# Eight-core attention and feed-forward layer: first work reordered, weight split by row halves, transposed input of self-attention doubled

**Profiler page.** One profiled execution on the slowest core, in us unless ns is written; L12 is line 12 of the kernel. 1 busy time (PEld: TensorE's weight loads), 2 busy tenths in 40 slices (PEclk: granted clock), 3 DMA queues, 4 the chain that ended last, 5 costly groups with the idle time before them and its releaser, 6 DMA issues.

```text
span 182.3 us, 4388 instructions; the slowest of 8 cores (177.5 to 182.3 us)
## 1 busy us (share of the span) xinstructions
PE 161.9 (89%) x1771; PEld 111.8 (61%) x1772; DVE 110.5 (61%) x309; ACT 75.9 (42%) x182; POOL 31.2 (17%) x46
## 2 busy tenths in 40 slices
PE   5978779669999999999999999999989999888763
PEld 1334535435477767868688688886668975664321
DVE  1855602975283979999638443740338919756992
ACT  2021523541455555758634573352213344326431
POOL 2050000500051402335100000000600050011560
PEclk9999999985999999999999999999999999999999
DMA  5899999985800000000598025024203510000001
GB/s 131 204 196 188 218 276 262 239 221 157 314 5 2 0 6 1 0 4 0 164 277 320 3 69 165 4 110 74 53 4 119 97 27 2 0 5 0 0 2 58
DMA packets 14603, 18.12 MB, mean 99 GB/s; under 512 B 5579, under 2 KB 9939, under 8 KB 14582
## 3 DMA queue, kind: packets, MB, share of 16 engines
q1 hardware_dynamic: 14582, 17.84, 36.6%
HBM read 16.45 MB, written 1.32 MB: 97 GB/s over the span
## 4 chain that ended last, share of the span: by engine, by line
PE 59%; DVE 15%; issue 6%; SPq 6%; DMA 6%; ACT 5%; POOL 0%; DVEq 0%
PE bank L1173 10%; PE bank L1156 8%; PE bank L1227 7%; PE bank L1304 7%; DMA w_ipa<-in_W_ipa 6%; PE bank L1189 5%; PE bank L1220 5%; PE bank L1202 4%; PE bank L1140 3%; PE bank L1114 2%; PE bank L1333 2%; SPq L328 2%; DVE lg L899 2%; DVE hs L955 2%; DVE c_u L829 2%
## 5 line engine op out<-in xcount | busy, mean ns | idle before, releaser
L508 ACT ACTIVATE kT<-bank 128x504 f32<-128x504 f32 x16 | 9.4, 589 | 19.0 <-PE bank L1156 18.8
L1387 PE MATMUL bank<-fcrow,ones 128*128 128x512 bf16 x52 | 13.9, 417 | 2.1 <-POOL fcrow L462 2.1
L531 ACT ACTIVATE pr<-bank,negmax 128x252 f32<-128x252 f32 x32 | 14.6, 465 | 0.0
L515 ACT ACTIVATE v<-bank 128x512 f32<-128x512 f32 (+1 forms) x16 | 9.6, 598 | 11.3 <-PE bank L1173 11.3
L803 DVE TENSOR_SCALAR pr<-pr,rinv 128x252 f32<-128x252 f32 x32 | 13.2, 454 | 0.6
L809 DVE COPY oT<-bank 128x128 f32<-128x128 f32 x16 | 4.6, 287 | 13.6 <-PE bank L1220 13.6
L1220 PEld LDWEIGHTS bank<-pT,v 128*64 128x64 f32 x256 | 8.8, 137 | 5.2 <-issue 3.6
L426 POOL TENSOR_TENSOR w_q<-w_raw,w_unit 128x1024 bf16<-128x1024 f32 x4 | 7.7, 1920 | 20.9 <-DVE w_raw L853 20.9
L1387 PEld LDWEIGHTS bank<-fcrow,ones 128*128 128x128 bf16 x52 | 5.2, 105 | 9.8 <-issue 3.7
L1189 PE MATMUL bank<-kT,qT 64*64 64x256 f32 x128 | 9.6, 420 | 1.6 <-issue 1.0
L442 POOL TENSOR_TENSOR rstd<-var,minus_half 128x1 f32<-128x1 f32 x3 | 1.7, 555 | 54.3 <-DVE var L701 44.4
(11 more groups left out here) (163 smaller groups left out, 369.1 us busy)
## 6 DMA issues: line engine op xcount, KB each, us to landing
w_ipa<-in_W_ipa SPq DMA_DIRECT2D x4, 384.0 KB, 11.7
ctx_raw<-in_ctxT SPq DMA_DIRECT2D x2, 512.0 KB, 9.6
a_wk<-in_Wk SPq DMA_DIRECT2D x2, 512.0 KB, 9.2
a_wq<-in_Wq SPq DMA_DIRECT2D x2, 512.0 KB, 11.1
a_wv<-in_Wv SPq DMA_DIRECT2D x2, 512.0 KB, 11.3
a_wo<-in_Wo SPq DMA_DIRECT2D x1, 1024.0 KB, 14.2
w_raw<-in_w_fc SPq DMA_DIRECT2D x1, 1024.0 KB, 7.6
w_raw<-in_w_proj SPq DMA_DIRECT2D x1, 1024.0 KB, 9.7
```

Source lines behind the costliest of these rows:

```text
L515: act.activation(v[j // G % 2][0:m, j % G, :], v_bank[0:m, :], ACT.Copy).then_inc(S["v_done"], 1)
L531: m = act.activation(pr[q][:, b, 0:ORG], s_view[q][:, b, 0:ORG], ACT.Exp, bias=negmax[q][:, 0, b:b + 1], accum_out=sums[q][:, 0, b:b + 1])
L1387: pe.matmul(spare[:], ones[:], fcrow[:, 0:512], start=True, stop=True)
```

**Timings so far.**

| what | value |
|---|---|
| timed runs | 185.38 us median of 3 (183.37 to 188.49) |
| profiled execution, its own time | 184.13 us |
| span of the slowest core (core 6); of all cores | 182.3 us; 177.5 to 182.3 us |
| mean granted TensorE clock, core 6; core 4 | 0.981; 1.000 |
| TensorE matmul busy | 161.9 us, 89% of the span |
| VectorE, ScalarE, GpSimd busy | 61%, 42%, 17% |
| share of TensorE in the chain that ended last | 59% |

**Computes.**

```python
# x (32, 64, 256), ctx (32, 256, 192): the last 4 context rows are image tokens
def block1(x, ctx):                       # cross-attention, 16 heads of 64, rank-32 additions to Wq, Wk, Wv, Wo
    q = x @ Wq + lora_q(x)
    k = ctx[:, :252] @ Wk + lora_k(ctx[:, :252]);  v = ctx[:, :252] @ Wv + lora_v(ctx[:, :252])
    o = attention(q, k, v) + attention(q, ctx[:, 252:] @ Wk_ipa, ctx[:, 252:] @ Wv_ipa)
    return o @ Wo + bo + lora_o(o)
def block2(x):                            # causal self-attention, 16 heads, relative term from R = x @ Wr + br
    Q, K, V = x @ Wq2 + bq, x @ Wk2, x @ Wv2
    logits = Q @ K.T / 8 + causal_mask + einsum('bhtn,ntp->bhtp', R, shifted(b_nd))
    return softmax(logits) @ V @ Wproj + bproj
def block3(x):                            # inputs and weights rounded to shared-exponent blocks of 32
    h = gelu(einsum('bsk,nk->bsn', quant(x), quant(w_fc)) + b_fc)
    return einsum('bsk,nk->bsn', quant(h), quant(w_proj)) + b_proj
x = x + block1(layernorm(x), ctx_768);  x = x + block2(layernorm(x));  x = x + block3(layernorm(x))
```

**Patch.** The rounding and the remainder of the weights go by row halves (`k`, 128 rows each) for both halves of the key columns, and for the values in the rounding and in VectorE's remainder. The keys of step 3 move ahead of the image products, and the rank-32 products ahead of the first scores; values 2 and 3 and the last query products leave step 0. VectorE and ScalarE lists follow the new order, and the four unread matmuls ahead of the first keys go away. In self-attention `bxnT` gets one buffer for each tile, `b_xnT(1)` comes between the two halves of the first tile's values, and the end of the stage is put in another order. Cut to its core:

```diff
-        bxnT = sb("bxnT", [P, DK, P])
+        bxnT = [sb(f"bxnT{t}", [P, DK, P]) for t in range(TILES)]
...
             def weight_high(key, h, hi, w, ready):
-                act.wait_ge(S["lora_merged"], nth(key, 2 * h + 1))
-                act.activation(hi[:, :, cols], w[:, :, cols], ACT.Copy).then_inc(S[ready], 1)
+                for k in range(2):
+                    act.wait_ge(S["lora_merged"], nth(key, 2 * h + k))
+                    act.activation(hi[:, k, cols], w[:, k, cols], ACT.Copy).then_inc(S[ready], 1)
...
             key_copy(2)
+            key_copy(3)
             image_copy(0)
             value_copy(0)
             image_keys_copy(0)
+            weight_high("v", 1, wv_hi, a_wv, "wv_hi_ready")
             value_copy(1)
             exps(0)
-            weight_high("v", 1, wv_hi, a_wv, "wv_hi_ready")
+            value_copy(2)
             exps(1)
-            value_copy(2)
             weight_high("k", 1, wk_hi, a_wk, "wk_hi_ready")
...
             bpt_copy(1, 0)
+            bpt_copy(1, 1)
             b_second_output(0)
-            bpt_copy(1, 1)
             b_second_output(1)
...
             def keys_low(h):
-                dve.wait_ge(S["wk_hi_ready"], h + 1)
-                dve.tensor_tensor(wk_lo[:, :, cols], a_wk[:, :, cols], wk_hi[:, :, cols].bitcast(F32), ALU.subtract).then_inc(S["wk_split"], 1)
+                for k in range(2):
+                    dve.wait_ge(S["wk_hi_ready"], 2 * h + k + 1)
+                    dve.tensor_tensor(wk_lo[:, k, cols], a_wk[:, k, cols], wk_hi[:, k, cols].bitcast(F32), ALU.subtract).then_inc(S["wk_split"], 1)
...
             def bxnT_copy(t):
                 dve.wait_ge(S["bxnT_full"], t + 1)
-                wait(dve, S["bv_full"], 2 * t)
-                dve.tensor_copy(bxnT[:], ...)
+                dve.tensor_copy(bxnT[t][:], ...)
...
             merge("k", 1)
+            keys_low(0)
             xnT_copy()
-            keys_low(0)
...
             values_low()
-            maxima(0)
             merge("v", 2)
             merge("v", 3)
+            maxima(0)
+            merge("k", 2)
+            merge("k", 3)
             maxima(1)
             norm(0)
-            merge("k", 2)
-            merge("k", 3)
             keys_low(1)
...
             lora_product("v", 1)
-            pe.wait_ge(S["wk_hi_ready"], 1)
-            keep_busy(4, ipa_bank)
             keys(0)
             keys(1)
             queries(0)
             keys(2)
+            keys(3)
             image_products(0)
             values(0)
             image_keys(0)
-            scores(0)
-            values(1)
             lora_product("v", 2)
             lora_product("v", 3)
             lora_product("k", 2)
             lora_product("k", 3)
+            scores(0)
+            values(1)
+            values(2)
+            lora_product("q", 2)
+            lora_product("q", 3)
+            values(3)
...
             b_values(0, 0)
+            b_xnT(1)
             b_values(0, 1)
-            b_xnT(1)
...
             b_project(0, 0)
+            b_project(0, 1)
             b_transposes(1, 0)
-            b_project(0, 1)
+            b_transposes(1, 1)
             b_pvs(1, (0,))
-            b_transposes(1, 1)
+            b_pvs(1, (1,))
             b_project(1, 0)
-            b_pvs(1, (1,))
             b_project(1, 1)
```

More of the change, by code:

```diff
@@ L346, in _ @@
             sp.dma_start(factors["o"][:], d["lora_o"]).then_inc(S["ld_lora_o"], 16)
-            sp.wait_ge(S["wk_split"], 2)
-            sp.wait_ge(S["wv_split"], 2)
+            sp.wait_ge(S["wk_split"], 4)
+            sp.wait_ge(S["wv_split"], 3)
             sp.wait_ge(S["lora_full"], nth("q", 3))
@@ L407, in values_low @@
                 cols = slice(HALF, 2 * HALF)
-                pool.wait_ge(S["wv_hi_ready"], 2)
-                pool.wait_ge(S["wv_split"], 1)
+                pool.wait_ge(S["wv_hi_ready"], 4)
+                pool.wait_ge(S["wv_split"], 2)
                 pool.tensor_tensor(wv_lo[:, :, cols], a_wv[:, :, cols], wv_hi[:, :, cols].bitcast(F32), ALU.subtract).then_inc(S["wv_split"], 1)
@@ L614, in _ @@
             image_keys_copy(0)
+            weight_high("v", 1, wv_hi, a_wv, "wv_hi_ready")
             value_copy(1)
             exps(0)
-            weight_high("v", 1, wv_hi, a_wv, "wv_hi_ready")
+            value_copy(2)
             exps(1)
-            value_copy(2)
             weight_high("k", 1, wk_hi, a_wk, "wk_hi_ready")
             for i in range(STEPS):
-                if i + 3 < STEPS:
+                if 0 < i < STEPS - 3:
                     key_copy(i + 3)
@@ L774, in keys_low @@
                 cols = slice(h * HALF, (h + 1) * HALF)
-                dve.wait_ge(S["wk_hi_ready"], h + 1)
-                dve.tensor_tensor(wk_lo[:, :, cols], a_wk[:, :, cols], wk_hi[:, :, cols].bitcast(F32), ALU.subtract).then_inc(S["wk_split"], 1)
+                for k in range(2):
+                    dve.wait_ge(S["wk_hi_ready"], 2 * h + k + 1)
+                    dve.tensor_tensor(wk_lo[:, k, cols], a_wk[:, k, cols], wk_hi[:, k, cols].bitcast(F32), ALU.subtract).then_inc(S["wk_split"], 1)
             def values_low():
-                dve.wait_ge(S["wv_hi_ready"], 1)
-                dve.tensor_tensor(wv_lo[:, :, 0:HALF], a_wv[:, :, 0:HALF], wv_hi[:, :, 0:HALF].bitcast(F32), ALU.subtract).then_inc(S["wv_split"], 1)
+                for k in range(2):
+                    dve.wait_ge(S["wv_hi_ready"], k + 1)
+                    dve.tensor_tensor(wv_lo[:, k, 0:HALF], a_wv[:, k, 0:HALF], wv_hi[:, k, 0:HALF].bitcast(F32), ALU.subtract).then_inc(S["wv_split"], 1)
             def maxima(i):
@@ L866, in bxnT_copy @@
                 dve.wait_ge(S["bxnT_full"], t + 1)
-                wait(dve, S["bv_full"], 2 * t)
-                dve.tensor_copy(bxnT[:], b_xnT_bank[t][:, 0:D].rearrange("p (k n) -> p k n", n=P)).then_inc(S["bxnT_done"], 1)
+                dve.tensor_copy(bxnT[t][:], b_xnT_bank[t][:, 0:D].rearrange("p (k n) -> p k n", n=P)).then_inc(S["bxnT_done"], 1)
             def r_copy(t):
@@ L1145, in keys @@
                 if i == 0 or i == G:
-                    pe.wait_ge(S["wk_split"], n + 1)
+                    pe.wait_ge(S["wk_split"], 2 * n + 2)
                 if h == 0:
@@ L1162, in values @@
                 if j == 0 or j == G:
-                    pe.wait_ge(S["wv_split"], n + 1)
+                    pe.wait_ge(S["wv_split"], n + 2)
                     pe.wait_ge(S["lora_merged"], nth("k", 1))
@@ L1280, in b_coefficients @@
                     for k in range(DK):
-                        m = pe.matmul(b_r_bank[t][:, g * P:(g + 1) * P], b_wr[:, k, g * P:(g + 1) * P], bxnT[:, k, :], start=(k == 0), stop=(k == DK - 1))
+                        m = pe.matmul(b_r_bank[t][:, g * P:(g + 1) * P], b_wr[:, k, g * P:(g + 1) * P], bxnT[t][:, k, :], start=(k == 0), stop=(k == DK - 1))
                 m.then_inc(S["r_full"], 1)
@@ L1296, in b_relative, with by_head @@
                             m.then_inc(S["z_full"], 1)
-            def by_head(dst, w, h):
+            def by_head(dst, w, t, h):
                 for n in range(2 * G):
@@ L1303, in by_head @@
                         for b in range(TB):
-                            m = pe.matmul(dst[b * T:(b + 1) * T, n * T:(n + 1) * T], w[:, k, col:col + DH], bxnT[:, k, b * T:(b + 1) * T],
+                            m = pe.matmul(dst[b * T:(b + 1) * T, n * T:(n + 1) * T], w[:, k, col:col + DH], bxnT[t][:, k, b * T:(b + 1) * T],
                                           start=(k == 0), stop=(k == DK - 1))
@@ L1312, in b_queries @@
                     pe.wait_ge(S["bq_done"], 1)
-                by_head(b_q_bank[t][h], b_wq, h).then_inc(S["bq_full"], 1)
+                by_head(b_q_bank[t][h], b_wq, t, h).then_inc(S["bq_full"], 1)
             def b_keys(t, h):
@@ L1322, in b_keys @@
                     pe.wait_ge(S["z_done"], 2)
-                by_head(b_k_bank[t][h], b_wk, h).then_inc(S["bk_full"], 1)
+                by_head(b_k_bank[t][h], b_wk, t, h).then_inc(S["bk_full"], 1)
             def b_values(t, h):
@@ L1332, in b_values @@
                 for k in range(DK):
-                    m = pe.matmul(b_v_bank[t][h][:], bxnT[:, k, :], b_wv[:, k, h * 512:(h + 1) * 512], start=(k == 0), stop=(k == DK - 1))
+                    m = pe.matmul(b_v_bank[t][h][:], bxnT[t][:, k, :], b_wv[:, k, h * 512:(h + 1) * 512], start=(k == 0), stop=(k == DK - 1))
                 m.then_inc(S["bv_full"], 1)
```

**Effect.** Change in run time: -3.4%.

The changed kernel takes 179.08 us (median of 5 runs, 177.31 to 194.18) against 185.38 us, a ratio of 0.9658 (95% interval 0.9603 to 0.9713). Put beside the kernel before a second time, it took 180.17 us against 184.19 us, a ratio of 0.9792 (0.9715 to 0.9868), which leaves open whether the gain is over 2%. Ratios and median spans are taken over the fast runs alone: left out are runs in which four of the eight cores were over 1% slower than the other four at a lower clock, or which lay over 1.5% above the fastest of their kernel. The time is that of the slowest of eight cores, which wanders by some us from run to run; the median span of a core is steadier: 174.7 us (24 spans) in the first comparison, 175.0 us (32 spans) against 179.9 us (48 spans) in the second.

What follows compares the result with a forecast made beforehand. TensorE, with nearly no gap from about 48 to 130 us, was taken to set the pace. The sum was 185.4 - 4 (start) - 1.5 (clock) - 2 (self-attention and its end) = 178 us, range 174.5 to 181.8.

Steps and rivals of the forecast that it cites:

- The start: Cross-attention's first work: the fifth block of values, at 40.14 us before, should start near 36 us, about 4 us earlier.
- One premise: TensorE has nearly no gap from about 48 to 130 us, so a gain before that stretch reaches the end.
- Keys of step 3 in the gap before the image products: In TensorE's 1.69 us wait for a load: 1.35 us of matmuls at full clock go in, taken out of step 0.
- The clock: TensorE's granted clock, 0.60 from 40 to 48 us: fewer gaps spare some cores the dip, about 1.5 us for the slowest.
- Self-attention: Self-attention and its end: 0.5 us from the second transposed input's copy and about 1.5 us at the end.
- the doubled input: In self-attention, the 0.44 us copy of the second transposed input moves under the matmuls of the values: 0.5 us.
- the order of the end: Last projection: second values product and copy leave the place between its halves, first projection is done earlier: about 1.5 us.
- The counter-case: Without four unread matmuls, the clock falls near 15 us, stays low until 36 us, costs 10 us: time near 188 us.

**Why the prediction came near in the sum, and where its steps missed.**

**The main cause.** The start became shorter, by the new order of the first work and the clock that it keeps up, and self-attention became shorter too. Told by stages, as means over the eight cores of one profile of the kernel before and one of the changed kernel (the second of two): the fifth block of values of cross-attention starts 2.8 us earlier, the stretch from there to the first values of self-attention, where the clock had fallen, is 1.4 us shorter, and the stretch from those to the last residual, the addition to X that ends the stage, 1.2 us. So 4.2 of 5.4 us lie ahead of self-attention. With the new order of the first work alone the median span of a core fell by 3.4 us, with the self-attention part alone by 2.8 us (16 spans of a core each, too few to say which is worth more), and with both by 4.9 us (179.9 to 175.0 us, on another chip).

Most of the start's gain is one wait. Before, VectorE scaled the first probabilities while GpSimd subtracted the second half of the value weights; of the two scalings one took 2.45 us where others take 0.35 us, and the merges of the key weights, their split and the next copies stood behind it. The third to the fifth block of values took 7.65 us, and takes 4.69 us in the changed kernel. With GpSimd starting its subtraction later, and nothing else changed, the scalings went from 2.72 to 0.61 us, those blocks took 5.55 us and the median span fell by 2.2 us. With the normalisation moved behind the merges, and nothing else changed, they took 5.41 us and the span fell by 2.5 us. The change does both: the merges come first, and the subtraction is over when the scaling starts.

The Trainium skill, page "SBUF — State Buffer", section "Who interferes with whom", says that VectorE and GpSimd share a pair of ports as an exclusive lock, that `tensor_scalar` can take it, and that whoever comes second is held until the first is done. The traces agree: the second scaling of the kernel before ended 0.15 us after the subtraction (34.88 and 34.73 us), and merges with one input from PSUM ran beside it at their usual 1.40 us.

**The total.** 178.0 us was forecast (174.5 to 181.8); 179.08 us was measured, 6.3 us less than before. When the two kernels were compared again it was 4.0 us less instead of the 7.4 us forecast, so the closeness of the first figure is in part luck. One premise failed: that a gain ahead of the stretch from 48 to 130 us, in which TensorE has nearly no gap, reaches the end. It reaches the first values of self-attention (2.69 us at the fifth block are 2.71 us there on core 4), but behind them a wait for loads takes some of it back.

**The start, 4 us forecast.** On a core with full clock in both traces the fifth block of values came 2.69 us earlier (38.47 to 35.78 us). The step that failed is the place the count began: it took the fifth block at 40.14 us on core 6, where the image weights landed late (products at 23.19 us against 21.52 us on core 4), and set it against a forecast of 36 us that no late load disturbed. The reason was half right. That the merges no longer stand behind the normalisation was named; that the normalisation itself was held for 2.1 us was not read, though the chain of waits had 2.02 us of issue time between the two scalings and the write behind them.

**Keys of step 3 in the gap before the image products.** They were to fill a wait for a load, and found a wait of their own: the copy of the keys of step 2 stands behind the rounding of the value weights and the query copy on ScalarE, so they waited 1.02 us, and the image products started 1.16 us later. So little of the block's 1.35 us was hidden in the gap.

**The clock, 1.5 us forecast for the slowest core.** The mechanism holds: with unread matmuls in TensorE's gaps ahead of 40 us, and nothing else changed, the granted clock stayed at 1.00 between 30 and 48 us on all eight cores, where between 40 and 48 us it had been 0.60 to 0.96 on seven. The Trainium skill, page "TensorE: Matmul & The Clock Gate", Part 1, says that the slow clock is the default state and that activity releases it; the filled gaps agree. The gaps are not the whole of it: with the self-attention part alone, whose first work has the same gaps, two cores lost the clock and not seven. The size fits too. From the fifth block to the first values of self-attention the seven cores took 88.0 to 89.4 us, the one that kept the clock 86.6 us, and all eight with the gaps filled 86.5 to 86.6 us: the fall cost 1.5 to 2.9 us, and core 6, for which nearly 3 us was read, 2.9 us. By the ratio, the time fell by 1.5 us (0.3 to 2.7 us) with the gaps filled. But there a mean gain of 2.0 us in that stretch was followed by a loss of 1.8 us up to the last residual, so the median span hardly moved.

**Self-attention, 0.5 us from the doubled input and 1.5 us from the order of the end.** The doubled input brought the first tile's scores 0.78 us forward beyond the start's gain (3.49 less 2.71 us on core 4), and there all of it was lost again: the loads of the second tile's relative term took 6.40 us to their mask instead of 5.53 us, a term that the sum did not have. The end was worth 1.85 us (4.47 less 2.62 us), a little more than forecast. With the self-attention part alone both sizes come out on all eight cores: from the first values to the scores 4.74 or 4.75 us against 5.52 or 5.53 us before, from the second tile's logits (its scores plus the relative term) to the last residual 13.30 or 13.31 us against 15.14 or 15.15 us. In the second profile of the whole change the two together gave less, 1.2 us in the mean; on seven of its eight cores another chain ended last there, through the products with the values of the first tile, for which TensorE waited 1.3 to 1.9 us.

**The counter-case**, 10 us lost to a fall of the clock near 15 us without the four unread matmuls. From 12 to 30 us the clock was 1.00 on seven of the eight cores in each of two profiles of the change. The eighth had 0.70 between 20 and 30 us in the first and 0.79 between 12 and 20 us in the second, where its third block of values started at 34.38 us against 30.07 to 32.08 us on the others, and it was the slowest core of that execution (176.7 us). So such a fall comes on one core of eight, with a start some 2 to 4 us later and not 10. The kernel with the gaps filled, which has the four matmuls, shows one such core too (0.79), so that their absence is the reason is not shown; no run put them back.

**What to carry to other kernels.**

Look for an instruction that takes several times as long as its like, and ask what ran on the engine next to it: here one scaling of 2.45 us among scalings of 0.35 us stood behind 2.1 to 2.2 of the 2.7 us by which the fifth block of values came earlier. With eight cores, read a step from cores with the same clock and loads in both traces, as the slowest core mixes a wait that the change touches with late loads and a fallen clock. A stage that comes earlier meets its loads earlier too: ask which transfer will be late next.

**What the runs showed that was not expected.**

- Cores that arrive together seem to pay for it at their loads. From the first issue of the second tile's relative term to its mask, cores took 5.5 to 5.9 us in the kernel before, where the first values of self-attention started between 125.0 and 129.5 us. With the gaps filled, seven cores started them between 124.4 and 125.9 us and took 6.2 to 7.8 us, and the eighth, at 128.5 us, took 5.5 us. So a start that is more alike on all cores gives part of its gain back. That sharing of the memory is the reason was not tried.
- The clock can fall at a second place. In the kernel before with the normalisation behind the merges, one core that kept the clock at 40 us had 0.70 between 152 and 156 us, ahead of the last projections; with the gaps filled three had 0.59 to 0.70 there, and took 1.6 us longer from the second tile's logits to the last residual than the others (16.7 to 16.8 us against 15.1 us).
- The start now meets a load: TensorE gets to the products with the second half of the image weights at 37.6 to 41.9 us instead of 41.3 to 45.3 us, and on four of eight cores of the second profile it waited, up to 2.04 us. In the first profile two cores waited 7.83 and 5.25 us there, their clock was at 0.50 when the products ran, and they were the slowest two (185.6 and 182.8 us). With the new first work alone one core waited 4.33 us and was the slowest (183.0 us). Whether this load sets the time of the slowest core in other runs was not tried.
